# Retention and feed-forward in one program block, with norms by pairs of tiles and feed-forward weights finished inside the retention chunks

## The chip, the cores and the metric

The kernel runs on one core of a Trainium2 chip (trn2). The metric is the device time of that core in microseconds (us). The kernel before has a median of 1166.74 us over 3 runs (1164.79 to 1167.05).

## What is computed

The reference runs four post-norm sublayers over x of shape 1 x 1024 x 256, all in float32:

```
x = layernorm(x + retention(x))        # 8 heads of 32, chunks of 32
x = layernorm(x + ffn(x))              # 4-bit weights, LoRA rank 16
x = layernorm(x + attention(x))        # 32 query heads, 4 key/value heads, RoPE
x = layernorm(x + moe(x))              # 32 experts, top 4

ffn:  w_up   = ((q_up - 7.5) * scale_up).T ; w_down likewise, a scale per 64 inputs
      y1 = x @ w_up + b_up + x @ a_up @ b_up_lora ; x2 = relu(y1)
      y2 = x2 @ w_down + b_down + x2 @ a_down @ b_down_lora
```

The change touches only the first two sublayers: the retention and the feed-forward with a hidden width of 1024.

## The kernel before

TensorE is PE, VectorE is DVE, ScalarE is ACT, GpSimd is POOL and SyncE is SP. The kernel is written by hand: each engine has its own list of instructions, and the only order between engines is that of semaphores (`wait_ge`, `then_inc`). Nothing is scheduled by a planner. A stage is one `Block`; at its end all engines meet at a barrier.

**Split products.** Large products keep float32 accuracy by splitting each operand into a high part (rounded to `float32r`) and a low part (the rest). `split_matmul` (L53) issues three matmuls: high by high, low by high and high by low. So every operand needs a copy (the high part) and a subtraction (the low part).

**The token tile.** `x_tok` holds the 1024 tokens as 8 tiles of 128. `xT_h` and `xT_l` hold its transpose, split.

**`retention_stage`** works in chunks of 128 tokens (8 chunks, four of the reference's each). After the loads, PE makes queries and keys for all tokens (8 groups of 6 matmuls, `qkT`). Then, for chunk c, PE does in this order: the state update product (L350), queries times state (L359), scores times values (L362, in one bank with the one before), the scores of chunk c+1 (L335), and keys and values of chunk c+2 (`project`). DVE does for chunk c: masked scores `aT` (L436), bias of `kv` (L423), `kg` and `qgT` (L426, L429: two SBUF products with gains), `fresh` (L442), the residual into `x_tok` (L444), the state (L447, twice), the norm's statistics (L74), and one eighth of the feed-forward's dequantisation (`dequantise`, L239). The scores of the next chunk on DVE come behind all of this.

GpSimd meanwhile prepares operands that only the attention stage reads (`prepare_first`, L162 to L181: cosine and sine tables times norm weights, and the split of the first weights).

Behind the last chunk PE makes six of the eight LoRA products a times b (`lora`, L226 and L231), which are added to the dequantised weights. Then the norm (`Norm`): `dve_moments` for all 8 tiles, one reciprocal square root on GpSimd (L91, L93), `dve_scale` for all tiles (L85), and per tile two transposes on PE (L102), the high part on ACT (L112) and the low part on DVE (L117), through two PSUM banks.

**`ffn_stage`** begins with the last two LoRA products; then DVE adds LoRA to each of 8 weight pieces out of PSUM (L540), ACT copies the high part (L517) and DVE makes the low part (L533). The up product of one half of the tokens has 8 groups f of 6 matmuls; each is followed by bias and relu on DVE (L557), the high part on ACT (L522) and the low part on DVE (L548, two SBUF inputs). Then the down product: 4 token tiles of 24 matmuls, each followed by the residual (L564, L567) and the statistics (L74). The same for the second half, and the same `Norm` behind it, through four banks. SP clears the expert stage's result rows (8 MB, L1319) at this stage's start.

What sets the order around the change is therefore the text of the engine lists itself: a waiting instruction holds everything behind it on its engine.

```
            for c in range(NT):
                dve.wait_ge(score_mm, c + 1)
                dve.tensor_tensor(aT[...], ps[:, 2:6, 0:2 * P], decay[...], ALU.mult).then_inc(aT_done, 1)
                if c + 1 < NT:
                    keys_values(c + 1)
```

## Time and profile before

| | |
|---|---|
| median of 3 runs | 1166.74 us |
| the profiled execution, its own time | 1168.29 us |
| its span, from the first to the last instruction | 1166.3 us |
| mean granted PE clock over the span | 0.939 |
| PE busy | 1049.8 us (90%) |
| DVE busy | 788.7 us (68%) |
| ACT busy | 608.4 us (52%) |
| GpSimd busy | 577.3 us (50%) |
| retention: first PE matmul to the last chunk's | 10.84 to 83.48 us |
| between the last chunk and the first up product | 83.48 to 107.59 us |
| feed-forward products | 107.59 to 155.72 us |
| second norm, to the attention stage's first matmul | 155.72 to 165.72 us |

The times in the lower half are read from the timeline and count from the start of the span. The shares of the whole span say little about this change, since it touches the first 166 us alone. A granted clock of 1.00 is 2.4 GHz and one of 0.50 is 1.2 GHz. An instruction's record is some 0.08 us longer than its distance to the next one where an engine works without a gap, so a chain on one engine is summed by distances and a chain across engines by records.

### The profile page before, as it was taken

Reading aid. Unit: us, or ns where it says so; the run is one execution under the profiler, and the core shown is the slowest. Engines: PE = TensorE matmul, PEld = TensorE weight load, DVE = VectorE, ACT = ScalarE, POOL = GpSimd, SP = SyncE. Lnnn points to the kernel's source line nnn. Section 1 sums busy time; section 2 is a strip of 40 time slices with the busy share of each in tenths; the row PEclk is TensorE's granted clock in tenths of the full one; section 3 lists DMA queues with packets and bytes.
Section 4 is the critical chain, followed back from the end, with each engine's and each line's share of the span. In section 5 each row is a group of like instructions: output and inputs, shape, how many; then the busy total and the mean of one; then the engine's idle time right before and its main releaser. Section 6 shows DMA issues by size and latency. Waiting matters only on the chain. (4 is left out here: it accounts for less than half of the span.)

```text
span 1166.3 us, 23016 instructions
## 1 busy us (share of the span) xinstructions
PE 1049.8 (90%) x6380; PEld 914.3 (78%) x6380; DVE 788.7 (68%) x1851; ACT 608.4 (52%) x1777; POOL 577.3 (50%) x638
## 2 busy tenths in 40 slices
PE   6888976999999999899999989999999998679990
PEld 4765875888888888788888878888888887569980
DVE  2866755776767777576777657677776775455676
ACT  3003223665666666566666656666656664136541
POOL 0520015555567466556756655665656453145076
PEclk9875987999999999999999999999999999569995
DMA  9505310102002011200201220020010101189982
GB/s 284 143 1 178 107 55 1 28 20 73 20 19 57 27 20 32 63 20 19 62 22 20 45 50 20 19 64 19 20 28 20 28 20 28 47 297 401 403 279 85
DMA packets 55338, 91.71 MB, mean 79 GB/s; under 512 B 15104, under 2 KB 33536, under 8 KB 54048
## 3 DMA queue, kind: packets, MB, share of 16 engines
q1 hardware_dynamic: 41904, 72.40, 20.8%
q10 hardware_dynamic: 10224, 9.31, 2.3%
q0 software_dynamic: 3072, 8.39, 2.2%
q8 instruction: 58, 0.95, 0.4%
q14 instruction: 80, 0.66, 0.2%
HBM read 79.59 MB, written 18.74 MB: 84 GB/s over the span
## 5 line engine op out<-in xcount | busy, mean ns | idle before, releaser
L945 ACT ACTIVATE a_probs<-ps,a_nbias 128x128 f32<-128x128 f32 (+7 forms) x256 | 192.8, 753 | 156.2 <-DVE a_nbias L1059 154.9
L1059 DVE CUSTOM_DVE_ANT_0 ps<-ps,a_mask,a_nqrs 128x128 f32<-128x128 f32 (+7 forms) x256 | 206.8, 822 | 62.4 <-issue 38.0
L1071 DVE TENSOR_TENSOR a_pT_l<-ps,a_pT_h 128x512 fp32r<-128x512 f32 x288 | 185.2, 685 | 92.5 <-ACT a_pT_h L955 92.4
L817 POOL TENSOR_TENSOR a_qsum<-a_qrot 128x512 f32<-128x512 f32 x64 | 82.1, 1283 | 233.9 <-DVE a_qrot L709 233.9
L955 ACT ACTIVATE a_pT_h<-ps 128x512 fp32r<-128x512 f32 x288 | 159.8, 620 | 11.2 <-PE ps L1216 10.4
L1216 PE MATMUL ps<-ident,a_probs 128*128 128x128 f32 x1152 | 154.9, 274 | 4.7 <-DVE a_pT_l L1071 3.7
L55 PE MATMUL ps<-a_kT_h,a_qT_h 128*128 128x512 f32 (+3 forms) x384 | 132.8, 346 | 14.1 <-issue 4.7
L1216 PEld LDWEIGHTS ps<-ident,a_probs 128*128 128x128 f32 x1152 | 130.2, 140 | 18.0 <-DVE a_pT_l L1071 7.9
L56 PE MATMUL ps<-a_kT_l,a_qT_h 128*128 128x512 f32 (+3 forms) x384 | 133.6, 348 | 0.0
L57 PE MATMUL ps<-a_kT_h,a_qT_l 128*128 128x512 f32 (+3 forms) x384 | 133.3, 347 | 0.0
L55 PE MATMUL ps<-a_pT_h,a_v_h 128*128 128x512 f32 x288 | 126.2, 438 | 0.0
L56 PE MATMUL ps<-a_pT_l,a_v_h 128*128 128x512 f32 x288 | 113.8, 395 | 0.0
L57 PE MATMUL ps<-a_pT_h,a_v_l 128*128 128x512 f32 x288 | 113.8, 395 | 0.0
L831 POOL TENSOR_TENSOR a_oT<-a_oT,a_recip 128x512 f32<-128x512 f32 x64 | 99.5, 1555 | 17.1 <-ACT a_oT L992 11.7
L55 PEld LDWEIGHTS ps<-a_kT_h,a_qT_h 128*128 128x128 f32 x384 | 72.7, 189 | 34.6 <-issue 12.7
L842 POOL TENSOR_TENSOR a_oT_l<-a_oT,a_oT_h 128x512 fp32r<-128x512 f32 x64 | 85.1, 1329 | 9.6 <-POOL a_oT_h L838 7.9
L992 ACT ACTIVATE a_oT<-ps 128x512 f32<-128x512 f32 x64 | 38.4, 601 | 86.7 <-PE ps L57 86.1
L55 PE MATMUL ps<-a_wset_h,a_oT_h 128*128 128x256 f32 x256 | 77.9, 304 | 6.4 <-POOL a_oT_l L842 4.8
L56 PEld LDWEIGHTS ps<-a_kT_l,a_qT_h 128*128 128x128 f32 x384 | 72.8, 190 | 12.9
L923 ACT ACTIVATE a_square<-ps 128x128 f32<-128x128 f32 x256 | 67.0, 280 | 23.9 <-DVE a_qrot L709 23.1
L57 PEld LDWEIGHTS ps<-a_kT_h,a_qT_l 128*128 128x128 f32 x384 | 72.9, 190 | 8.5
L1039 DVE TENSOR_TENSOR a_qrot<-ps,a_cosw 128x512 f32<-128x512 f32 x64 | 44.1, 689 | 47.8 <-PE ps L57 36.3
(266 smaller groups left out, 2480.4 us busy)
## 6 DMA issues: line engine op xcount, KB each, us to landing
m_w<-in_m_w SPq DMA_DIRECT2D x63, 384.0 KB, 14.8
a_recip<-recip_rows SPq DMA_DIRECT2D x64, 256.0 KB, 3.7
a_wset<-in_a_wset SPq DMA_DIRECT2D x8, 1024.0 KB, 6.0
y_rows<-in_c_zero SPq DMA_DIRECT2D x1, 8064.0 KB, 27.6
y_rows<-m_yb ACTq DMA_DIRECT2D x63, 128.0 KB
r_xT<-in_xT SPq DMA_DIRECT2D x1, 1024.0 KB, 5.7
x_tok<-in_x SPq DMA_DIRECT2D x1, 1024.0 KB, 9.5
f_quant<-in_f_up_q SPq DMA_DIRECT2D x1, 1024.0 KB, 12.0
```

Of the source, the lines that this page charges most:

```text
L55: pe.matmul(out, w_h, x_h, start=start, stop=False)
L56: pe.matmul(out, w_h, x_l, start=False, stop=False)
L57: return pe.matmul(out, w_l, x_h, start=False, stop=stop)
L817: pool.tensor_tensor(qsum[:], qrot[:, 0, :], qrot[:, 1, :], ALU.add).then_inc(q_sum, 1)
L831: pool.tensor_tensor(oT[:].rearrange("p (h q) -> p h q", h=SET), oT[:].rearrange("p (h q) -> p h q", h=SET), recip[:].rearrange("p (q h) - ...
L842: pool.tensor_tensor(oT_l[:, s % 2, :], oT[:], oT_h[:, s % 2, :].bitcast(F32), ALU.subtract)\
L923: act.activation(square[:, s % 2, h, :], ps[:, 4, h * HD:(h + 1) * HD], ACT.Square, accum_out=qss[:, s % 2, h:h + 1]).then_inc(q_sq, 1)
L945: act.activation(probs[:, s % 2, h, 0:L], score_bank(s, h), ACT.Exp, scale=-1.0, bias=nbias[:, s % 2, h:h + 1], accum_out=total[:, s % 2, ...
L955: act.activation(pT_h[:, u % FBUF, :], turn_bank(("p", s, kt)), ACT.Copy).then_inc(pT_hi, 1)
L1059: dve.tensor_tensor_reduce(out=score_bank(s, hh), in0=score_bank(s, hh), in1=mask[:, S - L:S], scale=nqrs[:, s % 2, hh:hh + 1], scalar=-MA ...
L1071: dve.tensor_tensor(pT_l[:, u % FBUF, :], turn_bank(("p", s, kt)), pT_h[:, u % FBUF, :].bitcast(F32), ALU.subtract).then_inc(pT_lo, 1)
L1216: end = pe.transpose(turn_bank(("p", s, kt))[:, h * P:(h + 1) * P], probs[:, s % 2, h, kt * P:(kt + 1) * P], ident)
```

## The change

It does six things, all in the first two sublayers.

1. **One block.** `retention_stage` and `ffn_stage` become `first_stages`; the barrier between them goes. The up weights' split lies where the attention stage later keeps its second weight set, and `aT` lies over the dead `xT`.
2. **LoRA early and in the chunks.** The four LoRA operands are loaded from ACT's queue, first of all. PE makes four products before anything else and one in each of chunks 3 to 6. ACT copies them out of PSUM (`lora_w`).
3. **Gains on GpSimd.** `kg` and `qgT` move from DVE to GpSimd, `state` has two buffers, and DVE's order in a chunk is new: the state before the residual.
4. **Weights in the chunks.** GpSimd adds LoRA to the dequantised weights (`weights_full`) and makes the low parts (`weights_low`), ACT the high parts (`weights_hi`). `prepare_first` comes behind them.
5. **Norms by pairs.** `PairNorm` makes moments tile by tile, the reciprocal square root for two tiles, and transposes two tiles into one bank. Pairs 0 to 2 of the first norm are done in chunks 3 to 7, pair 3 within the first up products. Of the second norm, pairs 0 and 1 lie in the second half of the feed-forward.
6. **The clearing DMA** is issued by SP behind the loads, at the start.

The core of the diff:

```diff
+    def pool_rstd(self, pool, p):
+        cols = slice(2 * p, 2 * p + 2)
+        pool.wait_ge(self.s_mv, 2 * p + 2)
+        pool.tensor_scalar(self.var[:, cols], self.mv[:, cols, 1], LN_EPS, None, ALU.add).then_inc(self.s_rstd, 1)
+        pool.wait_ge(self.s_rstd, 2 * p + 2)
+        pool.tensor_tensor(self.rstd[:, cols], self.var[:, cols], self.power[:, cols], ALU.pow).then_inc(self.s_rstd, 1)
+    def tensor(self, pe, p):
+        pe.wait_ge(self.s_x, 2 * p + 2)
+        for j in range(2):
+            for k in range(KD):
+                last = pe.transpose(self.bank(p)[:, k, j * P:(j + 1) * P], self.x[:, 2 * p + j, k * P:(k + 1) * P],
+                                    self.ident)
+        last.then_inc(self.s_tr, 1)
...
         @block.tensor
         def _(pe):
+            pe.wait_ge(ffn.lora_loaded, 16 * 4)
+            for n in range(EARLY):
+                ffn.lora(pe, ps[:, 2 + n, :], n)
             pe.wait_ge(wqk_lo, 1)
...
             for c in range(NT):
-                pe.wait_ge(kg_done, c + 1)
                 pe.wait_ge(kv_done, 2 * c + 2)
+                if c in LATE:
+                    ffn.lora(pe, ps[:, c % 2, :], LATE[c])
...
-                pe.wait_ge(aT_done, c + 1)
                 if c >= 1:
                     pe.wait_ge(out_done, c)
                 for g in range(2):
-                    pe.matmul(ps[:, 6, g * P:(g + 1) * P], qgT[:, c % 2, g, :], state[:, g, :],
+                    pe.matmul(ps[:, 6, g * P:(g + 1) * P], qgT[:, c % 2, g, :], state[:, c % 2, g, :],
                               start=(g == 0), stop=False, skip_group_check=True)
+                pe.wait_ge(aT_done, c + 1)
...
+            gains(0)
+            for c in range(NT):
+                if c + 1 < NT:
+                    gains(c + 1)
+                if c in (2, 4, 6):
+                    rnorm.pool_rstd(pool, c // 2 - 1)
+                if c >= 1:
+                    weights_full(c - 1)
+                if 2 <= c < 6:
+                    weights_low(c - 2)
+            rnorm.pool_rstd(pool, 3)
+            weights_full(7)
+            for n in range(4, 8):
+                weights_low(n)
             operands.prepare_first(pool)
-            norm.pool(pool)
+            for p in range(4):
+                fnorm.pool_rstd(pool, p)
...
+                    dve.wait_ge(state_mm, c + 1)
+                    dve.tensor_tensor(fresh[:], ps[:, 7, 0:D], blockdiag[:], ALU.mult).then_inc(fresh_done, 1)
...
+                else:
+                    rnorm.dve_lo(dve, 0)
+                    rnorm.dve_lo(dve, 1)
+                ffn.dequantise(dve, c)
+                if c in (3, 5, 7):
+                    rnorm.dve_scale(dve, c - 3)
+                    rnorm.dve_scale(dve, c - 2)
                 dve.wait_ge(out_mm, c + 1)
                 dve.tensor_tensor(x_tok[:, c, :], ps[:, 6, 0:D], x_tok[:, c, :], ALU.add).then_inc(out_done, 1)
...
+                    if n == 1:
+                        rnorm.dve_scale(dve, 6)
+                        rnorm.dve_scale(dve, 7)
+                    if n == 4:
+                        rnorm.dve_lo(dve, 3)
+                    if th == 1 and f >= FT - ROWS_Q:
+                        fnorm.dve_scale(dve, f - (FT - ROWS_Q))
```

Three places show how the lists now stand. First GpSimd. In the kernel before it prepares the attention's operands (`a_...`) during the chunks, then waits for the moments:

```order
L169 TENSOR_TENSOR a_cosw<-a_cosw,a_normw 128x1024 [waits a_const_loaded,r_loaded]
L169 TENSOR_TENSOR a_sinw<-a_sinw,a_normw 128x8x64 x2
L169 TENSOR_TENSOR a_cosw<-a_cosw,a_normw 128x1024
L169 TENSOR_TENSOR a_sinw<-a_sinw,a_normw 128x8x64 x2
L171 CAST a_wkv_h<-a_wkv 128x512 [waits a_wkv_loaded]
L173 TENSOR_TENSOR a_wkv_l<-a_wkv,a_wkv_h 128x512 [waits a_wkv_hi]
...
L91 TENSOR_SCALAR rn_var<-rn_mv 128x8 [waits rn_mv_done]
L93 TENSOR_TENSOR rn_rstd<-rn_var,rn_power 128x8 [waits rn_rstd_done]
```

Now it does the retention's gains (`r_kg`, `r_qgT`) and the feed-forward's weights (`f_scale` is the dequantised weight, `a_wset_h` and `a_wset_l` its split) in the chunks. The place is chunk 3's turn, and then the passage from the last chunk to the attention's tables:

```order
L560 TENSOR_TENSOR r_kg<-r_kv,r_kgain 128x256 [waits r_state_mm,r_kv_done]
L565 TENSOR_TENSOR r_qgT<-r_qkT,r_qgain 128x256 [waits r_out_mm]
L571 TENSOR_TENSOR f_scale<-f_lora_w,f_scale 128x512 [waits f_lora_done,f_w_scaled]
L575 TENSOR_TENSOR a_wset_l<-f_scale,a_wset_h 128x512 [waits r_w_hi]
...
L207 TENSOR_SCALAR rn_var<-rn_mv 128x2 [waits rn_mv_done]
L209 TENSOR_TENSOR rn_rstd<-rn_var,rn_power 128x2 [waits rn_rstd_done]
L571 TENSOR_TENSOR f_scale<-f_lora_w,f_scale 128x512 [waits f_lora_done,f_w_scaled]
L575 TENSOR_TENSOR f_w1l<-f_scale,f_w1h 128x512 [waits r_w_hi] x4
L169 TENSOR_TENSOR a_cosw<-a_cosw,a_normw 128x1024 [waits a_const_loaded]
```

The tables moved from beside the chunks to beside the up products, behind four weight pieces that wait for ACT.

Second PE, from the last chunk to the first up product. Before:

```order
L359 MATMUL ps<-r_state,r_qgT 128x128 [waits r_aT_done,r_out_done,r_state_done,r_qg_done]
L359 MATMUL ps<-r_state,r_qgT 128x128
L362 MATMUL ps<-r_kv,r_aT 128x32 x8
L226 MATMUL ps<-f_lora_b,f_lora_a 128x512 [waits r_aT_done,f_loaded]
L226 MATMUL ps<-f_lora_b,f_lora_a 128x512 x3
L231 MATMUL ps<-f_lora_b,f_lora_a 128x256 x4
L102 MATMUL ps<-ident,x_tok 128x128 [waits rn_x_done,r_out_done]
...
L483 UNCONDITIONAL_BRANCH [waits barrier_Pool_Activation_PE_DVE_SP_release]
L231 MATMUL ps<-f_lora_b,f_lora_a 128x256 x4
L55 MATMUL ps<-xT_h,f_w0h 128x512 [waits f_w_lo]
```

In the change, from the transposes of pairs 0 and 1 ahead of the last chunk's output to the first up product:

```order
L224 MATMUL ps<-ident,x_tok 128x128 [waits rn_x_done,f_lora_done,r_kv_done]
L224 MATMUL ps<-ident,x_tok 128x128 x3
L224 MATMUL ps<-ident,x_tok 128x128 [waits rn_x_done]
L224 MATMUL ps<-ident,x_tok 128x128 x3
L446 MATMUL ps<-r_state,r_qgT 128x128 [waits r_state_done,r_out_done,r_qg_done,r_kv_done]
...
L450 MATMUL ps<-r_kv,r_aT 128x32 [waits r_aT_done]
L450 MATMUL ps<-r_kv,r_aT 128x32 x7
L224 MATMUL ps<-ident,x_tok 128x128 [waits rn_x_done,r_fresh_done]
L224 MATMUL ps<-ident,x_tok 128x128 x3
L55 MATMUL ps<-xT_h,a_wset_h 128x512 [waits rn_lo_done,r_w_lo]
```

The LoRA products, the barrier and the waits for all eight tiles are gone from between the last chunk's products and the first `xT_h` matmul; the transposes of pair 2 stand there.

Third DVE in the up products, where the lines L663 (bias and relu) and L654 (low part of the hidden values) alternate. In the first half it now also has tiles 6 and 7 of the first norm and their low part, in the second half the scaling of the second norm's first four tiles (the last rows are one of these):

```order
L235 TENSOR_TENSOR xT_l<-ps,xT_h 128x2x256 [waits rn_hi_done]
L663 TENSOR_SCALAR f_hid<-ps,f_b_up 128x512 [waits r_up_mm] x2
L654 TENSOR_TENSOR f_hid_l<-f_hid,f_hid_h 128x512 [waits r_hid_hi]
L214 TENSOR_SCALAR x_tok<-x_tok,rn_mv,rn_rstd 128x256 [waits rn_rstd_done] x2
...
L663 TENSOR_SCALAR f_hid<-ps,f_b_up 128x512 [waits r_hid_lo,r_up_mm]
L654 TENSOR_TENSOR f_hid_l<-f_hid,f_hid_h 128x512 [waits r_hid_hi]
L235 TENSOR_TENSOR xT_l<-ps,xT_h 128x2x256 [waits rn_hi_done]
...
L654 TENSOR_TENSOR f_hid_l<-f_hid,f_hid_h 128x512 [waits r_hid_hi]
L214 TENSOR_SCALAR x_tok<-x_tok,fn_mv,fn_rstd 128x256 [waits fn_rstd_done]
L663 TENSOR_SCALAR f_hid<-ps,f_b_up 128x512 [waits r_hid_lo,r_up_mm]
L654 TENSOR_TENSOR f_hid_l<-f_hid,f_hid_h 128x512 [waits r_hid_hi]
```

Before, L557 and L548 alternated there with nothing between.

## Rows read from the trace of the kernel before

**Rows 1.** Busy time by stretch; columns: us, each engine's busy us (instructions), PE clock, DMA share, GB/s.
```profile
10.84:16.07 5.23, 5.23 (x13) 4.10 (x14) 2.42 (x3) 1.63 (x2) 0.00 (x0) 1.00 1.10 364
16.07:24.44 8.37, 8.37 (x38) 6.78 (x36) 0.00 (x0) 4.12 (x6) 0.00 (x0) 1.00 1.05 264
24.44:83.48 59.04, 47.95 (x370) 42.37 (x368) 43.96 (x83) 0.69 (x1) 20.50 (x17) 0.86 0.37 92
83.48:107.59 24.11, 18.66 (x41) 10.07 (x40) 14.63 (x40) 6.78 (x14) 2.02 (x3) 0.50 0.24 86
107.59:120.68 13.09, 13.09 (x49) 10.44 (x49) 11.86 (x19) 5.20 (x10) 0.00 (x0) 0.85 0.99 315
120.68:155.72 35.04, 34.85 (x241) 32.10 (x239) 21.96 (x42) 6.21 (x10) 0.00 (x0) 1.00 0.19 60
155.72:165.72 10.00, 3.91 (x16) 3.09 (x17) 7.20 (x26) 3.06 (x8) 1.94 (x3) 0.68 0.00 0
```

**Rows 2.** Timeline of PE, one undisturbed chunk; columns: start us, us, instruction [idle before].
```profile
35.54 0.68 PE L359 MATMUL ps<-r_state,r_qgT 128*128 128x128 f32 x4 [0.90 <-DVE r_aT L436]
36.06 1.87 PE L362 MATMUL ps<-r_kv,r_aT 128*128 128x32 f32 x16
37.86 0.73 PE L335 MATMUL ps<-r_qkT 32*128 32x128 f32 x16
...
40.01 0.61 PE L350 MATMUL ps<-r_kv,r_kg 128*128 128x128 f32 x4
41.23 0.68 PE L359 MATMUL ps<-r_state,r_qgT 128*128 128x128 f32 x4 [0.62 <-DVE r_aT L436]
```

**Rows 3.** Timeline of DVE in chunks 1 to 3 and in the first norm.
```profile
38.31 0.60 DVE L447 SCALAR_TENSOR_TENSOR r_state<-r_state,r_chunk_gain,r_fresh 128x128 f32<-128x128 f32 x2
...
39.17 0.67 DVE L239 SCALAR_TENSOR_TENSOR f_scale<-f_quant,f_scale 128x512 f32<-128x512 int32 x1
39.76 1.22 DVE L436 TENSOR_TENSOR r_aT<-ps,r_decay 128x1024 f32<-128x1024 f32 x1
...
43.66 0.42 DVE L444 TENSOR_TENSOR x_tok<-ps,x_tok 128x256 f32<-128x256 f32 x1 [1.02 <-PE ps L362]
44.00 2.77 DVE L447 SCALAR_TENSOR_TENSOR r_state<-r_state,r_chunk_gain,r_fresh 128x128 f32<-128x128 f32 x2
...
47.03 1.41 DVE L239 SCALAR_TENSOR_TENSOR f_scale<-f_quant,f_scale 128x512 f32<-128x512 int32 x1
...
88.14 2.67 DVE L85 TENSOR_SCALAR x_tok<-x_tok,rn_mv,rn_rstd 128x256 f32<-128x256 f32 x8 [2.13 <-POOL rn_rstd L93]
```

**Rows 4.** Timeline of GpSimd in the chunks and the first norm.
```profile
42.97 2.37 POOL L169 TENSOR_TENSOR a_cosw<-a_cosw,a_normw 128x1024 f32<-128x1024 f32 x1 [41.93 <-DMA a_normw<-in_a_normw]
45.30 2.59 POOL L169 TENSOR_TENSOR a_sinw<-a_sinw,a_normw 128x512 f32<-128x512 f32 x2
...
54.10 1.27 POOL L173 TENSOR_TENSOR a_wkv_l<-a_wkv,a_wkv_h 128x512 fp32r<-128x512 f32 x1
...
86.44 1.67 POOL L93 TENSOR_TENSOR rn_rstd<-rn_var,rn_power 128x8 f32<-128x8 f32 x1
```

**Rows 5.** Timeline of PE behind the last chunk: the LoRA products.
```profile
83.48 7.19 PE L226 MATMUL ps<-f_lora_b,f_lora_a 16*128 16x512 f32 x8
90.47 3.62 PE L231 MATMUL ps<-f_lora_b,f_lora_a 16*128 16x256 f32 x8
```

**Rows 6.** DMA issues of the first 180 us: KB each, median us from issue to landing.
```profile
f_lora_a<-in_f_down_a SPq DMA_DIRECT2D x1, 64.0 KB, 12.8
...
r_bqk<-in_r_bqk SPq DMA_DIRECT2D x1, 2.0 KB, 5.5
```

**Rows 7.** Timeline of SP's first DMA issues.
```profile
1.75 0.47 SPq L287 DMA_DIRECT2D r_bqk<-in_r_bqk  x1
```

**Rows 8.** Timeline of DVE in the up products of the feed-forward's second half.
```profile
139.90 0.75 DVE L557 TENSOR_SCALAR f_hid<-ps,f_b_up 128x512 f32<-128x512 f32 x1
140.56 0.68 DVE L548 TENSOR_TENSOR f_hid_l<-f_hid,f_hid_h 128x512 fp32r<-128x512 f32 x1
```

More of the change, by code:

```diff
@@ L230, in lora @@
                 row = 2 * (n - 4) + j
-                last = pe.matmul(ps[:, n, j * D:(j + 1) * D], self.lora_a[1][:, row * P:(row + 1) * P],
+                last = pe.matmul(bank[:, j * D:(j + 1) * D], self.lora_a[1][:, row * P:(row + 1) * P],
                                  self.lora_b[1][:], start=True, stop=True)
@@ L268, in retention_stage @@
+        sb = lambda n, s, dt=F32: ctx.enter_context(nc.sbuf_tensor(f"f_{n}", s, dt))
+        w, b_up, b_down, piece = ffn.scale, ffn.b_up, ffn.b_down, ffn.piece
+        w_h = [operands.wset_h[:, 1, :, :], sb("w1h", [P, FT, D], F32R)]
+        w_l = [operands.wset_l[:, 1, :, :], sb("w1l", [P, FT, D], F32R)]
+        hid = sb("hid", [P, 2, HALF])
+        hid_h = sb("hid_h", [P, FT, HALF], F32R)
+        hid_l = sb("hid_l", [P, FT, HALF], F32R)
         qk_loaded, loaded = sem("qk_loaded"), sem("loaded")
@@ L385, in _, with lora_copy, weights_hi @@
                 act.activation(xT_h[:, :, cols], xT[:, :, cols], ACT.Copy).then_inc(xT_hi, 1)
+            def lora_copy(n, bank):
+                act.wait_ge(ffn.lora_mm, n + 1)
+                if n >= EARLY:
+                    act.wait_ge(w_full, n - EARLY + 1)
+                act.activation(ffn.lora_w[:, n % EARLY, :], bank, ACT.Copy).then_inc(ffn.lora_done, 1)
+            def weights_hi(n):
+                act.wait_ge(w_full, n + 1)
+                act.activation(piece(n, w_h), piece(n, w), ACT.Copy).then_inc(w_hi, 1)
+            for n in range(EARLY):
+                lora_copy(n, ps[:, 2 + n, :])
             act.wait_ge(loaded, 16 * N_LOADS)
@@ L392, in _ @@
                                bias=bqk[:, f:f + 1]).then_inc(qkT_done, 1)
-            norm.scalar_hi(act)
+            for c in range(1, NT - 1):
+                if c in LATE:
+                    lora_copy(LATE[c], ps[:, c % 2, :])
+                if c - 1 < 4:
+                    weights_hi(c - 1)
+            for p in range(3):
+                rnorm.scalar_hi(act, p)
+            act.wait_ge(up_mm, 1)
+            for n in range(NHALF * FT):
+                act.wait_ge(relu_done, n + 1)
+                if n >= FT:
+                    act.wait_ge(down_mm, ROWS_Q)
+                act.activation(hid_h[:, n % FT, :], hid[:, n % 2, :], ACT.Copy).then_inc(hid_hi, 1)
+                if n < 4:
+                    weights_hi(4 + n)
+                if n == 3:
+                    rnorm.scalar_hi(act, 3)
+            for p in range(4):
+                fnorm.scalar_hi(act, p)
         @block.gpsimd
@@ new lines, in _ @@
+                    if c >= 1:
+                        dve.wait_ge(out_mm, c)
+                    for g in range(2):
+                        last = dve.scalar_tensor_tensor(out=state[:, (c + 1) % 2, g, :], in0=state[:, c % 2, g, :],
+                                                        scalar=chunk_gain[:, g:g + 1],
+                                                        in1=fresh[:, g * P:(g + 1) * P], op0=ALU.mult, op1=ALU.add)
+                    last.then_inc(state_done, 1)
+                else:
+                    rnorm.dve_lo(dve, 0)
+                    rnorm.dve_lo(dve, 1)
@@ L443, in _ @@
+                ffn.dequantise(dve, c)
+                if c in (3, 5, 7):
+                    rnorm.dve_scale(dve, c - 3)
+                    rnorm.dve_scale(dve, c - 2)
                 dve.wait_ge(out_mm, c + 1)
                 dve.tensor_tensor(x_tok[:, c, :], ps[:, 6, 0:D], x_tok[:, c, :], ALU.add).then_inc(out_done, 1)
-                dve.wait_ge(fresh_done, c + 1)
-                for g in range(2):
-                    last = dve.scalar_tensor_tensor(out=state[:, g, :], in0=state[:, g, :],
-                                                    scalar=chunk_gain[:, g:g + 1],
-                                                    in1=fresh[:, g * P:(g + 1) * P], op0=ALU.mult, op1=ALU.add)
```

330 lines of the change are left out of this document (177 added, 153 removed).

## The prediction

> **What bounds the kernel now.** I read the busy times by stretch first, then the timelines of the engines in each stretch. The change touches only the first 166 us. [Rows 1] cuts them at the first matmul, the chunks, the gap behind them, the up and down products and the second norm. The gap (83.48 to 107.59) is 24.1 us without an up or down product, all at a granted clock of 0.50. The chunks take 59.0 us, of which PE is busy 48.0 and DVE 44.0. The products (48.1 us) are PE's. The second norm is 10.0 us with PE busy 3.9.
>
> In an undisturbed chunk [rows 2] PE comes round in 5.7 us (35.54 to 41.23) and waits 0.6 to 0.9 us of it for the masked scores L436. DVE reaches them only behind residual, state, statistics and dequantisation. PE's own work is 0.52 + 1.80 for the output, 2.15 for scores and next keys and values, 0.6 for the state product: 5.1 us.
>
> The second thing to see is GpSimd's effect on DVE [rows 3, 4]. The two L447 take 0.60 us at 38.31, before GpSimd works, and 2.77 at 44.00, while L169 runs. L239 takes 0.67 at 39.17 and 1.41 at 47.03: GpSimd's record ends at 47.9, and 0.6 later L239 ends. L444 at 43.66 runs beside L169 and keeps its 0.42; it has one input in PSUM. So a DVE instruction with two SBUF inputs waits until the running GpSimd instruction has ended. The change puts more GpSimd work beside exactly such instructions, so this price enters twice.
>
> **The change part by part.** The sum is made against the profiled execution: span 1166.3, own time 1168.29, which is 1.5 us above the median of 1166.74. I take the difference over to the median.
>
> *Start: +4.* PE now makes four LoRA products before its first matmul, at 10.84 now. Their loads are ACT's first four issues. SP's third, at 1.75, lands 5.5 us later [rows 6, 7]; the fourth of ACT at about 2.25 would land at 7.75. Four products of 512 columns take 7.19 us at the low clock [rows 5], so the first projection starts at 14.95: +4.1. Ends: 0, if they finish under the wait for the operands; +11.4, if the last load takes the 12.8 us that one of them takes now [rows 6]. SP's own queue is four small loads shorter, and the clearing DMA goes out behind everything that is needed; both at nothing, since each load on that queue lands well before its new reader.
>
> *Chunks: -8.4.* DVE's turn loses `kg` and `qgT` and gets moments: scores 1.14, `kv` 0.67, `fresh` 0.34, state 0.52, dequantisation 0.60, residual 0.34, statistics 0.43, own hand-offs 0.4, together 4.45 us (distances between starts, [rows 3]). Masked scores now come right behind residual and statistics, so PE's wait for them mostly goes. Then the waits for GpSimd. One 512-wide GpSimd sum is 1.24 us (L173 at 54.10, [rows 4]); a 256-wide one I put at 0.7, a little over half. The two state instructions fall beside the gains: 0.7 a turn. Dequantisation falls beside `weights_full`, I judge, in every second turn (two weight sums stand there): 1.24, else 0.15. Four scalings add 1.3. From the first masked scores to the last: 7 x 4.45 + 7 x 0.73 + 3 x 1.39 + 1.3 = 41.7 us. Before it two projections and scores (3.6), behind it scores and output (3.1): 48.4. The sum for the undisturbed turn now gives 5.3 against 5.7 measured, so I add 0.27 a chunk: 50.6 against 59.0. PE needs 5.1 a turn, and 6.0 in the four with a LoRA product at full clock, so it is not the bound by much. Ends: 45 us with no such wait (-14), 62 us if both state instructions and dequantisation wait in every turn (+3). `kg` on GpSimd costs the chain nothing: it is ready some 3 us before PE asks.
>
> *Gap: -22.9.* Six LoRA products (10.8 us), the norm of 8 tiles, the barrier, two more products and four weight pieces lie between the last output and the first up product. Pairs 0 and 1 are done by then and the up weights are ready from the chunks. What is left is two scalings and four transposes: 1.2 us. Upper end 3 us, if DVE is late with them.
>
> *Products: +8.8.* Now the first 48 matmuls take 13.09 us, against 48 x 0.2325 at full clock (8.37 us for the projections' last 36, [rows 1]): PE should arrive warm, -1.9. Into the up products go six scalings and one low part on DVE (2.6) and two transposed pairs on PE (1.1). DVE is as tight as PE there, 0.75 + 0.68 a group [rows 8] against 1.40, so all of it counts: +3.7. Then the waits: L654, today's L548, has two SBUF inputs. Beside the first half's eight of them GpSimd has a `weights_full`, four `weights_low`, two cosine tables at 2.25 and two sine tables at 1.25 [rows 4]: 13.2 us of instructions. On average half of one is left when DVE asks: +6, and +1 in the second half. Ends: 0, and 14 if each waits for a whole one. In the down products DVE idles, which hides them. Late next would be GpSimd itself: its tables (20.5 us busy, [rows 1]) begin some 11 us behind the first up product and end near 36, and DVE wants the second norm's first root near 40.
>
> *Second norm: -4.1.* Only two tiles are left behind the last down product: sum, statistics and aggregate 1.1, root 1.0 (8 columns take 1.67, [rows 4]; for two I take half), two scalings 0.8, transposes at the low clock 1.2, high and low part 1.5, barrier 0.3: 5.9 against 10.0.
>
> Sum: 4.0 - 8.4 - 22.9 + 8.8 - 4.1 = -22.6. 1166.74 - 22.6 = 1144.1 us.
>
> **Two rules weighed.** In [rows 1] the clock stays at 0.50 through 24.1 us of which PE is busy 18.7, 10.8 of it LoRA products without a gap [rows 5]: matmuls of 16 rows did not raise it. The Trainium skill, page "TensorE: Matmul & The Clock Gate", Part 1, says that sustained matmul activity releases the throttle. By that rule the early LoRA products would hand a warm clock to the projections; the trace disagrees, and I follow it.
>
> The scaling L85 has one SBUF tensor and takes 0.33 us for 256 columns [rows 3], as much as a two-input instruction. The Trainium skill, page "SBUF — State Buffer", section "Who interferes with whom", says that a `tensor_scalar` from SBUF to SBUF can enter a two-port mode and then also blocks against GpSimd. No run here shows L85 beside GpSimd; its pace speaks against the fast mode.
>
> **The rivals.**
> - *GpSimd is out of the way* (its instructions fall where DVE reads PSUM): the products lose 1.8 instead of 8.8: 1137 us. For it: DVE has many single-input instructions. Against it: 44.00 and 47.03 above, and GpSimd now works without a gap. 0.10.
> - *The start or the clock is worse*: loads late by some 4 us, or the clock falls in the chunks as it did before (mean 0.86, [rows 1]), about 3 us each time: 1150 us. For it: the chunks keep the mix of short products beside which it fell. Against it: PE waits less. 0.18.
> - *LoRA products warm the clock*: the last piece at half price (-0.9) and the projections' first 12 matmuls at 0.2325 us instead of the 0.436 of the first stretch (5.23 us, [rows 1], though its clock column reads 1.00; -2.4): 1140.8 us. 0.05.
> - *The scalings block too*: eight to ten of them at 0.5: +4.3, 1148.4 us. 0.06.
> - *Slower*: the LoRA products, beside which the clock stayed at 0.50 [rows 1, 5], now stand in the chunks, and the clock falls there and does not come back. PE's chunk work of some 45 us at full clock becomes up to 90, 39 more than my 50.6: 1183 us. It decides once over 60% of the chunks run at the low clock. Against it: [rows 1] has 0.86 with idle gaps that the change mostly closes. 0.03.
>
> **How the numbers follow.** The forecast has 0.58 and stands at 1144. The range 1137 to 1152 takes in the first four rivals and the unknown waits for about half their width; late loads together with a fallen clock, full waits and the slow rival lie outside. A measurement tells 0.2% (2.3 us) from no change. Every case but the last is faster by far more: faster 0.96, same 0.01, slower 0.03.
>
> **What would show it.** Right: first projection matmul near 15 us; last chunk's output ending near 79; the first up product within 2 us of it; L654 at 1 to 2 us where `a_cosw` and `a_sinw` are made; attention's first matmul near 143. Wrong: an up product that starts 5 us behind the chunks (late weights), L654 at 0.68 throughout, a low clock in the chunks, or DVE waiting for the second norm's root in the up products.

## The result and the profile after

The changed kernel has a median of 1147.70 us over 4 runs (1146.96 to 1149.97); the kernel before, on the same chip, 1166.87 us. The ratio is 0.9843, 95% interval 0.9825 to 0.9861: 19.2 us less, forecast 22.6. The profiled execution took 1147.5 us, its span is 1145.7 us and its mean clock 0.950 (before 1168.29, 1166.3 and 0.939).

The busy times by stretch, cut as in [rows 1]: projections, chunks, gap, products, second norm; then the two halves of the chunks' middle.

```profile
15.90:29.37 13.47, 13.47 (x49) 10.74 (x49) 1.43 (x2) 6.35 (x9) 0.00 (x0) 1.00 1.08 264
29.37:82.71 53.34, 51.59 (x389) 42.90 (x387) 41.39 (x81) 6.69 (x11) 28.24 (x32) 0.87 0.81 235
82.71:83.66 0.95, 0.39 (x5) 0.41 (x5) 0.92 (x4) 0.00 (x0) 0.00 (x0) 1.00 0.00 0
83.66:142.34 58.68, 49.80 (x305) 43.94 (x304) 44.83 (x75) 14.36 (x24) 32.29 (x29) 0.97 0.00 1
142.34:147.75 5.41, 1.09 (x9) 0.64 (x7) 3.12 (x7) 1.19 (x2) 0.96 (x3) 0.93 0.00 0
...
48.75:61.63 12.88, 12.88 (x54) 9.88 (x53) 7.04 (x14) 1.86 (x3) 6.00 (x6) 0.50 1.01 327
61.63:73.82 12.19, 12.19 (x102) 10.01 (x101) 9.56 (x18) 1.83 (x3) 9.83 (x11) 1.00 0.60 187
```

Three things are to be seen. The gap has gone from 24.1 to 0.95 us. In the chunks PE is busy for 51.6 of 53.3 us, where it was 48.0 of 59.0. And over the 12.9 us of the sixth row the granted clock is 0.50: they carry 54 matmul records, the 12.2 us behind them 102.

The costliest group of PE in the chunks (31 to 83 us); the last column is all the idle time that PE had before it:

```profile
L450 PE MATMUL ps<-r_kv,r_aT 128*128 128x32 f32 x128 | 17.0, 290 | 1.8 <-DVE r_aT L624 1.8
```

PE waited 1.8 us in eight chunks, where it used to wait 0.6 to 0.9 us in each undisturbed one [rows 2] and 11 us in all (busy 47.95 of 59.04, [rows 1]).

The timeline of PE at the start. The first row answers to [rows 5], but stands ahead of the projections:

```profile
8.78 7.19 PE L287 MATMUL ps<-f_lora_b,f_lora_a 16*128 16x512 f32 x8 [8.78 <-DMA f_lora_b<-in_f_down_b]
15.90 0.80 PE L55 MATMUL ps<-xT_h,r_wqk_h 128*128 128x512 f32 x1
16.49 0.63 PE L56 MATMUL ps<-xT_l,r_wqk_h 128*128 128x512 f32 x1
...
20.74 0.40 PE L57 MATMUL ps<-xT_h,r_wqk_l 128*128 128x512 f32 x1
20.97 0.39 PE L55 MATMUL ps<-xT_h,r_wqk_h 128*128 128x512 f32 x1
```

The LoRA products take their 7.19 us, and the first ten matmuls behind them still come 0.43 us apart, the later ones 0.23. (The clock column of the first row above reads 1.00 for them too, as it does for the first stretch of [rows 1]; the pace says that they ran at the low clock.)

In the products, DVE:

```profile
87.41 0.68 DVE L654 TENSOR_TENSOR f_hid_l<-f_hid,f_hid_h 128x512 fp32r<-128x512 f32 x1
88.01 2.63 DVE L214 TENSOR_SCALAR x_tok<-x_tok,rn_mv,rn_rstd 128x256 f32<-128x256 f32 x2
...
97.91 1.59 DVE L654 TENSOR_TENSOR f_hid_l<-f_hid,f_hid_h 128x512 fp32r<-128x512 f32 x1
...
101.98 3.67 DVE L654 TENSOR_TENSOR f_hid_l<-f_hid,f_hid_h 128x512 fp32r<-128x512 f32 x2
...
124.94 0.41 DVE L214 TENSOR_SCALAR x_tok<-x_tok,fn_mv,fn_rstd 128x256 f32<-128x256 f32 x1
```

GpSimd beside it:

```profile
87.42 3.07 POOL L575 TENSOR_TENSOR f_w1l<-f_scale,f_w1h 128x512 fp32r<-128x512 f32 x2 [0.91 <-ACT f_w1h L517]
...
98.91 3.43 POOL L169 TENSOR_TENSOR a_sinw<-a_sinw,a_normw 128x512 f32<-128x512 f32 x2
102.30 2.80 POOL L169 TENSOR_TENSOR a_cosw<-a_cosw,a_normw 128x1024 f32<-128x1024 f32 x1
```

And PE behind the scalings at 88.01, then behind the pair at 101.98:

```profile
90.78 0.63 PE L224 MATMUL ps<-ident,x_tok 128*128 128x128 f32 x4 [2.67 <-DVE x_tok L214]
...
105.70 0.39 PE L55 MATMUL ps<-f_w1h,f_hid_h 128*128 128x256 f32 x1 [2.14 <-DVE f_hid_l L654]
...
106.25 0.41 PE L55 MATMUL ps<-f_w1h,f_hid_h 128*128 128x256 f32 x1
...
109.45 0.28 PE L55 MATMUL ps<-f_w1h,f_hid_h 128*128 128x256 f32 x1
```

The low parts wait for the tables, as [rows 3, 4] had it. So does the scaling: the pair at 88.01 ends at 90.64, 0.15 us behind GpSimd's record, and takes 1.9 us more than where GpSimd is idle (0.73 for the pair at 55.75). PE stands still for 2.67 us behind the scalings and 2.14 us behind the low parts, and then 17 matmuls of 256 columns come 0.21 us apart instead of 0.12.

### The profile page after: what moved, and what is told of

Its sections match the earlier page's. It is cut to its first block and busy times, and to the rows that moved or that the text cites. A ratio compares the mean times of both kernels' runs of the same rounds, so it can differ in the third digit from the quotient of the medians.

```text
span 1145.7 us, 22999 instructions
## 1 busy us (share of the span) xinstructions
PE 1042.1 (91%) x6376; PEld 908.3 (79%) x6376; DVE 778.5 (68%) x1808; ACT 610.5 (53%) x1777; POOL 614.0 (54%) x681
## 5 line engine op out<-in xcount | busy, mean ns | idle before, releaser
L1074 ACT ACTIVATE a_pT_h<-ps 128x512 fp32r<-128x512 f32 x288 | 159.7, 619 | 11.4 <-PE ps L1335 10.5
L56 PEld LDWEIGHTS ps<-a_kT_l,a_qT_h 128*128 128x128 f32 x384 | 72.8, 190 | 12.9
L1158 DVE TENSOR_TENSOR a_qrot<-ps,a_cosw 128x512 f32<-128x512 f32 x64 | 44.1, 689 | 48.8 <-PE ps L57 36.8
## 6 DMA issues: line engine op xcount, KB each, us to landing
x_tok<-in_x SPq DMA_DIRECT2D x1, 1024.0 KB, 10.4
```

The costliest lines, as they stand in the source:

```text
L56: pe.matmul(out, w_h, x_l, start=False, stop=False)
L1074: act.activation(pT_h[:, u % FBUF, :], turn_bank(("p", s, kt)), ACT.Copy).then_inc(pT_hi, 1)
```

## The experiments

One profile of each kernel gives the places below (us; the chunks from the first masked scores to the last output's end; the last low part is that of the second norm). The ratio is that of the medians, with the kernel before run on the same chip.

| kernel | first projection | chunks | first up product | last low part | span | ratio to before (95%) |
|---|---|---|---|---|---|---|
| before | 10.84 | 28.18 to 83.55 | 107.59 | 165.40 | 1166.3 | 1 |
| changed (after) | 15.90 | 33.12 to 82.71 | 83.66 | 147.41 | 1145.7 | 0.9843 (0.9825 to 0.9861) |
| after_again | 16.43 | 33.51 to 78.70 | 80.01 | 148.15 | 1144.5 | 0.9841 (0.9810 to 0.9872) |
| e1_tables_down | 15.87 | 32.81 to 78.60 | 79.54 | 139.92 | 1133.0 | 0.9774 (0.9752 to 0.9796) |
| e2_lora_after | 10.73 | 32.02 to 81.59 | 82.53 | 146.27 | 1143.4 | 0.9867 (0.9833 to 0.9901) |
| e3_late_small | 15.98 | 32.41 to 79.50 | 80.48 | 145.68 | 1147.0 | 0.9833 (0.9809 to 0.9858) |
| e4_gains_dve | 16.09 | 32.62 to 81.39 | 82.33 | 146.06 | 1143.4 | 0.9804 (0.9774 to 0.9834) |
| e5_tables_behind_roots | 16.19 | 33.53 to 84.22 | 84.45 | 151.94 | 1148.2 | 0.9837 (0.9804 to 0.9871) |
| e6_before_tables_down | 10.76 | 28.14 to 73.13 | 97.17 | 155.09 | 1154.2 | 0.9917 (0.9891 to 0.9943) |
| e7_combined | 11.08 | 32.65 to 75.87 | 76.82 | 137.64 | 1134.4 | 0.9791 (0.9751 to 0.9832) |
| e7_again | 10.65 | 31.69 to 75.54 | 76.49 | 137.88 | 1136.9 | 0.9769 (0.9734 to 0.9804) |
| e8_scale_gpsimd | 10.90 | 32.49 to 75.68 | 76.63 | 135.09 | 1138.4 | 0.9800 (0.9770 to 0.9829) |
| e8_again | 10.85 | 33.18 to 83.27 | 83.50 | 142.25 | 1144.3 | 0.9782 (0.9757 to 0.9807) |
| e9_gains_gpsimd | 10.64 | 32.87 to 79.75 | 80.69 | 138.68 | 1135.7 | 0.9774 (0.9751 to 0.9796) |

Behind the last low part the program is the same in all of them, yet the rest of the span is 993.1 to 1003.3 us (before 1000.9). So a difference of 2 or 3 us is read from the stages, not from the total.

### The tables out of the up products

```diff
-            operands.prepare_first(pool)
-            for p in range(4):
+            pool.wait_ge(hid_lo, FT)
+            operands.prepare_first(pool)
+            for p in range(2):
                 fnorm.pool_rstd(pool, p)
+            pool.wait_ge(hid_lo, 2 * FT)
+            operands.prepare_weights(pool)
+            for p in range(2, 4):
+                fnorm.pool_rstd(pool, p)
```

`prepare_first` keeps only the tables here, `prepare_weights` has the rest of it.

> GpSimd makes the cosine and sine tables only after DVE's last low part of the first half, and the split of the attention's first weights only after the last low part of the second half. Theory (GpSimd's instructions hold up DVE's two-input ones): in the changed kernel the three L654 groups beside the tables (97.91, 100.27, 101.98) take 3.55 us more than 0.68 each, and PE, after waiting 2.14 us for them, runs 17 matmuls of 256 columns at 0.215 instead of 0.119 us (1.6 us). All of it should go: 5.2 us off, about 1142.5 us against the changed kernel's 1147.7, and L654 at 0.68 from 96 us on. Rival (the added scalings and transposes are what makes the products longer): no gain, 1147 to 1148. Second rival (the tables then hold up the second norm's roots): the down products or the second half's scalings wait for fn_rstd, 1148 to 1152.

DVE's timeline in the variant, at the place of 101.98:

```profile
93.78 0.68 DVE L661 TENSOR_TENSOR f_hid_l<-f_hid,f_hid_h 128x512 fp32r<-128x512 f32 x1
...
96.69 1.47 DVE L661 TENSOR_TENSOR f_hid_l<-f_hid,f_hid_h 128x512 fp32r<-128x512 f32 x2
```

Measured: 1138.24 us median. From the first relu to the first of the second half it takes 27.69 us (81.23 to 108.92) against 32.56 (85.34 to 117.90): 4.9 less, as the theory said: 3.4 us of the low parts' waits lay beside the tables, and 1.6 us was the clock. Two low parts still wait 1.1 us between them, for GpSimd's weight pieces. The roots are not late. The last low part comes 7.5 us earlier; of the rest, 3.8 us lie in chunks that are the same as in the change and had less of the low clock, and 1.5 us go the other way in the second half, where the clock stood at 0.50 from 122.5 to 125.9, as it did not in the change.

### The early LoRA products behind the projections

```diff
-            pe.wait_ge(ffn.lora_loaded, 16 * 4)
-            for n in range(EARLY):
-                ffn.lora(pe, ps[:, 2 + n, :], n)
             pe.wait_ge(wqk_lo, 1)
...
+            pe.wait_ge(ffn.lora_loaded, 16 * 4)
+            for n in range(EARLY):
+                ffn.lora(pe, ps[:, 2 + n, :], n)
             pe.wait_ge(wkv_lo, 1)
```

Their loads move from ACT's queue to SP's, behind the retention's; ACT's copies of them stand behind the bias copies.

> The LoRA loads go behind the retention's loads on SP's queue, and the four early LoRA products behind the eight projections instead of ahead of them. Theory (the start lost 5.06 us because the products run at the low clock and the operand loads came 1.8 us later): the first projection starts at about 10.9 again, the four products cost about 1.0 us each at full clock (a late one takes 1.13), so 5.0 - 4.0 = 1 us is gained: 1146.6. Rival A (the LoRA products of 16 rows pull the clock down): they take 7.2 us and the projections of keys and values behind them run at twice their time: 1150 or more. Rival B (ACT's copies of them delay the bias copies or the first scores): the first scores wait for the copies, 1148 to 1149.

PE's timeline in the variant:

```profile
24.57 3.70 PE L287 MATMUL ps<-f_lora_b,f_lora_a 16*128 16x512 f32 x8
28.20 0.50 PE L55 MATMUL ps<-r_wkv_h,xT_h 128*128 128x512 f32 x1
```

The first projection is at 10.73 again and the products cost 3.7 us instead of 7.2; behind them the clock is still full. The last low part comes 1.1 us earlier, as expected. The total can't show so little: the median is 1148.39 us, but the four times are 1145.2, 1145.4, 1151.4 and 1152.0.

### Small late LoRA products

```diff
-            for j in range(2):
-                row = 2 * (n - 4) + j
-                last = pe.matmul(bank[:, j * D:(j + 1) * D], self.lora_a[1][:, row * P:(row + 1) * P],
-                                 self.lora_b[1][:], start=True, stop=True)
+            row = 2 * (n - 4)
+            last = pe.matmul(bank[:, 0:32], self.lora_a[1][:, row * P:(row + 1) * P],
+                             self.lora_b[1][:, 0:32], start=True, stop=True)
```

> Each of the four LoRA products in the chunks is one matmul of 32 columns instead of two of 256, so the feed-forward's down weights lack most of their LoRA part. It asks what the low clock between 50.35 and 61.6 us of the changed kernel comes from, and whether PE is the bound in those turns. Theory (the clock falls beside the mix of short matmuls and waits, as it did twice in the kernel before, and the LoRA products have no part in it): the fall stays, and only PE's 0.9 us a product goes where PE is the bound, 1 to 3 us: 1145 to 1147. Rival (the LoRA products bring the fall): no low clock in the chunks, 5 us more off: 1140 to 1142. If DVE is the bound of the turn and the fall stays: 1147.5.

Three stretches of its chunks (columns as in [rows 1]; the clock is the third from the right):

```profile
46.80:49.00 2.20, 2.20 (x20) 1.68 (x15) 2.13 (x5) 0.04 (x1) 2.20 (x3) 0.50 0.92 323
59.80:64.80 5.00, 5.00 (x33) 3.85 (x33) 3.75 (x8) 1.21 (x2) 4.34 (x6) 0.66 1.10 337
73.80:78.00 4.20, 4.20 (x36) 3.91 (x35) 3.49 (x6) 1.20 (x2) 1.27 (x1) 0.60 0.00 0
```

The clock falls three times, each time shortly, with only one matmul of 32 columns left of each LoRA product. So it is not the LoRA products that bring a fall. The chunks are 47.1 us long and the median is 1146.35 us. PE's wait in the chunks grows from 1.8 to 3.1 us:

```profile
L449 PE MATMUL ps<-r_kv,r_aT 128*128 128x32 f32 x128 | 15.6, 276 | 3.1 <-DVE r_aT L623 3.1
```

So a part of what was taken from PE comes back as waiting for DVE: the two are close.

Whether the LoRA products make a fall longer isn't told by this, since the length also differs between executions of one kernel (below).

### The gains back on DVE

```diff
                     keys_values(c + 1)
+                    gains(c + 1)
                     dve.wait_ge(state_mm, c + 1)
```

`gains` moves as it stands from GpSimd's list to DVE's.

> The gains kg and qgT go back from GpSimd to DVE, right behind the bias of kv. Theory (DVE's chain sets the turn): DVE gets 2 x 0.34 us a turn, and since both have two SBUF inputs they wait for GpSimd's weight sums in the turns that have them, so the chunks grow by 7 x 0.68 + 4 x 0.7, 5 to 8 us: 1153 to 1156. Rival (PE is the bound: busy 20.49 of the 21.1 us from 61.6 on): 0 to 2 us: 1148 to 1150.

PE's group with its idle time, then DVE in one turn beside GpSimd's sums:

```profile
L450 PE MATMUL ps<-r_kv,r_aT 128*128 128x32 f32 x128 | 17.1, 290 | 0.8 <-DVE r_aT L622 0.8
```

```profile
44.49 0.96 DVE L609 TENSOR_TENSOR r_kg<-r_kv,r_kgain 128x256 f32<-128x256 f32 x1
45.37 1.49 DVE L614 TENSOR_TENSOR r_qgT<-r_qkT,r_qgain 128x256 f32<-128x256 f32 x1
...
47.23 0.61 DVE L634 SCALAR_TENSOR_TENSOR r_state<-r_state,r_chunk_gain,r_fresh 128x128 f32<-128x128 f32 x2
```

My theory falls. The chunks take 48.8 us against 49.6, with the low clock for 13.7 us of them in both profiles (53.5 to 67.1 here, 48.0 to 61.7 in the change), and the median is 1143.95 us, not 1153. PE waits for DVE 0.8 us in all. DVE has 5.1 us more to do (15 gains of 0.34), and in the turns with GpSimd's sums the gains themselves wait (0.96 and 1.49). But the state pair stands at 0.61 again, where five of seven took 1.08 to 2.41 in the change. Above all PE, and not DVE, sets the turn.

### The tables beside the second half

```diff
-            operands.prepare_first(pool)
-            for p in range(4):
+            for p in range(2):
                 fnorm.pool_rstd(pool, p)
+            operands.prepare_first(pool)
+            operands.prepare_weights(pool)
+            for p in range(2, 4):
+                fnorm.pool_rstd(pool, p)
```

> GpSimd makes the second norm's first two roots first and only then the attention's tables and split weights, which so fall beside the up products of the second half and their four scalings L214, that GpSimd leaves alone in the changed kernel (0.41 us each). Theory (DVE's instructions with only SBUF operands wait for GpSimd, the scaling among them): some of the four L214 take 0.6 to 2 us, L654 of the second half 0.9 to 2.5, L663, which reads PSUM, keeps 0.75; the first half gets 4 to 5 us shorter and the second half as much longer, so about 1147 against 1147.7 (1144 to 1150). Rival (the 2.63 us of the pair at 88.01 had another reason, such as its new place behind the low part): L214 stays at 0.41 beside the tables. A second rival for the time: PE has slack in the second half, so that only the gain of the first half counts: 1142 to 1143.

GpSimd, and DVE beside it:

```profile
120.80 2.84 POOL L169 TENSOR_TENSOR a_cosw<-a_cosw,a_normw 128x1024 f32<-128x1024 f32 x1
123.60 2.99 POOL L169 TENSOR_TENSOR a_sinw<-a_sinw,a_normw 128x512 f32<-128x512 f32 x2
```

```profile
121.49 0.75 DVE L668 TENSOR_SCALAR f_hid<-ps,f_b_up 128x512 f32<-128x512 f32 x1
122.16 2.03 DVE L659 TENSOR_TENSOR f_hid_l<-f_hid,f_hid_h 128x512 fp32r<-128x512 f32 x1
124.11 1.35 DVE L216 TENSOR_SCALAR x_tok<-x_tok,fn_mv,fn_rstd 128x256 f32<-128x256 f32 x1
125.38 0.74 DVE L668 TENSOR_SCALAR f_hid<-ps,f_b_up 128x512 f32<-128x512 f32 x1
```

The four scalings, 0.41 each in the changed kernel, take 1.35, 0.69, 0.69 and 0.69. L668 is a `TENSOR_SCALAR` too, with its source in PSUM, and stays at 0.75. So a scaling from SBUF to SBUF does wait for GpSimd. From the first relu to the first of the second half it is 28.13 us (4.4 less), from there to the last sum 32.6 (8.1 more). Not all of this is waiting: the clock was low from 93.0 to 96.4 and from 127.1 to 137.4. The median is 1149.22 us.

### The kernel before, with the tables moved

```diff
-            operands.prepare_first(pool)
             norm.pool(pool)
...
         def _(pool):
+            pool.wait_ge(hid_lo, FT)
+            operands.prepare_first(pool)
+            pool.wait_ge(hid_lo, 2 * FT)
+            operands.prepare_weights(pool)
             norm.pool(pool)
```

> The kernel before, with one thing changed: GpSimd makes the tables and split weights in the feed-forward, the tables behind the first half's last low part, the split weights behind the second half's. Nothing else of the change is in it. Theory (a good part of what the chunks gained is that GpSimd's tables left them, not that DVE has fewer instructions): DVE's instructions in the chunks of the kernel before take 8.1 us more than their shortest form beside GpSimd; with PE's slack of some of it, 6 to 8 us go and nothing comes in the down products: ratio to the kernel before 0.993 to 0.995. Rival (the chunks are bound by PE and by the clock, the waits are hidden): 0.998 to 1.000. Second rival (the clock no longer falls where PE waited 3 us for DVE): another 3 to 4 us off, 0.990.

DVE's timeline where [rows 3] had 2.77 and 1.41, and then the chunks as a stretch:

```profile
43.92 0.60 DVE L448 SCALAR_TENSOR_TENSOR r_state<-r_state,r_chunk_gain,r_fresh 128x128 f32<-128x128 f32 x2
...
44.78 0.67 DVE L241 SCALAR_TENSOR_TENSOR f_scale<-f_quant,f_scale 128x512 f32<-128x512 int32 x1
```

```profile
24.41:73.13 48.72, 41.87 (x370) 36.95 (x368) 35.79 (x83) 0.69 (x1) 0.00 (x0) 0.97 0.46 111
```

Every turn is 5.7 us, the chunks are 10.4 us shorter, and nothing comes back: the last low part is 10.3 earlier, the ratio 0.9917, 9.7 us of 1166. That lies between the theory (0.993 to 0.995) and the second rival (0.990), and the interval takes in both. PE's busy time in this row and in that of [rows 1] parts the 10.3 us: it was idle 4.2 us less, and the same 370 matmuls kept it busy 6.1 us less (41.87 against 47.95), at a clock of 0.97 instead of 0.86. The clock's part is not one profile's chance alone: over whole executions the mean clock was 0.937 to 0.942 in the six of this kernel and 0.929 to 0.937 in the eleven of the kernel before. Why the clock fell less is not shown.

### A better version

**Combined.** e1, e2 and e4 in one:

> Three of the variants in one: tables and split weights behind the low parts, early LoRA products behind the projections with their loads on SP's queue, and the gains on DVE. Measured apart they gave ratios of 0.9774, 0.9867 and 0.9804 to the kernel before, against 0.9843 of the change. If they add up (0.9774 with 1 us off for the LoRA products and 0 to 4 us for the gains): 0.973 to 0.977. Rival (the gain of the gains on DVE was only a clock that fell less): no better than 0.977.

> The combined variant once more. Its first six times lay in two groups (1135.7 to 1140.0, and 1148.3 and 1149.3). Theory (the first stages are the same each time and the rest of the program varies with the clock): the second norm's last low part again ends between 137 and 142 us; 0.975 to 0.981. Rival (it has a slower course of its own in the chunks): that end is beyond 145 us in this profile.

Its chunks as a stretch, with no low clock at all, and PE's idle time in them:

```profile
28.82:75.87 47.05, 45.72 (x389) 38.42 (x388) 43.91 (x96) 6.54 (x11) 16.94 (x17) 1.00 0.93 271
```

```profile
L453 PE MATMUL ps<-r_kv,r_aT 128*128 128x32 f32 x128 | 15.6, 276 | 1.3 <-DVE r_aT L629 1.3
```

From the first masked scores to the last output that is 43.2 us. The chunks of the change would take about the same at full clock; an estimate from the turns that ran at full clock in after, after_again and e9 is 43.4. The median is 1139.62 us, then 1139.26. The ratios of 0.9791 and 0.9769 are no better than that of e1 alone (0.9774), so the expected sum of the three gains isn't shown in the total.

**Pair 3 scaled on GpSimd**, on top of it:

```diff
             rnorm.pool_rstd(pool, 3)
+            rnorm.pool_scale(pool, 6)
+            rnorm.pool_scale(pool, 7)
             weights_full(7)
...
-                    if n == 1:
-                        rnorm.dve_scale(dve, 6)
-                        rnorm.dve_scale(dve, 7)
```

> The combined variant with, in addition, the scalings of tiles 6 and 7 of the first norm on GpSimd, ahead of its last weight pieces, instead of on DVE between the low parts. Theory (the pair costs DVE 0.73 us and 1.9 us of waiting for GpSimd's weight sums, and DVE is as tight as PE in the up products): 2 to 2.6 us less than the combined variant. Rival (GpSimd's last four low parts come later by the two scalings, and the down products wait for them, or PE waits for the transposes of pair 3): 0 to 2 us more than the combined variant. Second rival (the wait moves to the low part that is then beside those sums): the same within 0.7 us.

> The combined variant with pair 3 scaled on GpSimd once more. In its first profile the second norm's last low part ended at 135.1 us, 2.5 us before that of the combined variant, yet the span was 4 us longer, and in the attention stage DVE stood 8.0 and 8.2 us with nothing to wait for at two turns of the loop (442 and 649 us), against 5.1 to 6.5 in nine other profiles. Theory (this stall belongs to the kernel, since its instruction lists have other lengths): again about 8 us at both places, and the time no better than the combined variant's. Rival (chance of one execution): 5 to 6.5 us this time, and 2 to 3 us less than the combined variant: ratio 0.973 to 0.977.

From the first relu to the first of the second half it takes 25.28 us against 28.13: 2.85 less, and 25.58 against 27.92 in the second pair of profiles. The combined variant had some low clock in that stretch both times. Against e1, which had none, it is 2.4 less. The stretch in e1, in the combined variant and here (columns as in [rows 1]):

```profile
81.23:108.92 27.69, 23.89 (x149) 20.80 (x148) 21.87 (x35) 7.63 (x13) 17.46 (x12) 1.00 0.01 1
78.51:106.64 28.13, 25.33 (x149) 21.97 (x148) 20.77 (x35) 7.62 (x13) 17.45 (x12) 0.94 0.01 1
78.31:103.59 25.28, 24.00 (x149) 20.88 (x148) 20.11 (x34) 7.56 (x13) 20.92 (x14) 1.00 0.01 1
```

The total shows none of it (1143.12, then 1142.67); in the second profile the clock was low in the chunks as well (50.1 us). DVE's timeline at a turn of the attention stage's loop:

```profile
441.89 0.69 DVE L1168 TENSOR_TENSOR a_qrot<-ps,a_cosw 128x512 f32<-128x512 f32 x1 [7.97 <-issue]
```

DVE stands 7.97 and 8.19 us there at the two turns, 7.81 and 7.52 in the second profile; in all other kernels it is 5.1 to 6.5. Both profiles of this kernel have it, so it seems to belong to it. The rest of the span behind the last low part is 1003.3 and 1002.1 us, the longest of all. At about 2.3 us at each of two turns the stall would take back more than the 2.85; that it is what lengthens the rest is argued, not shown.

**The same with the gains on GpSimd:**

> As the variant with pair 3 scaled on GpSimd, but with the gains kg and qgT on GpSimd, as in the change. Theory (PE is the bound of the chunks; it was idle for 1.3 us of them in the combined variant and 1.8 us in the change, so where the gains are made doesn't matter): the chunks take 43 to 44 us where the clock is full, as in the two variants with the gains on DVE (43.2), and the time is within 2 us of theirs. Rival (GpSimd's gains hold up DVE's state instructions, 1.1 us each instead of 0.62, and PE waits for that): 45 us or more at full clock.

The median is 1140.36 us, ratio 0.9774, and the stall is 5.4 and 5.6 us. Its chunks took 46.9 us, with the low clock for 6.8 us (58.8 to 65.6), so their length at full clock was not measured as a whole. From the first masked scores to the output of chunk 3, where both had the full clock, it is 20.1 us against 20.0 in the combined variant: where the gains are made hardly matters. The median is within 1.1 us of those of the combined variant and 2.8 us of that with pair 3 scaled on GpSimd. Against the changed kernel on the same chip (0.9841, 0.9810 to 0.9872) it is faster, the intervals don't meet. Of e1, e7 and e9 none can be told to be the best.

**The changed kernel again:**

> The changed kernel once more, unaltered, beside the variants. It asks whether the low clock in its chunks (13 us of it, from 48.9 us on) is the kernel's or the execution's, and how much the rest of the program varies. Theory (the fall comes and goes between executions of the same chunks): another profile has it at another place, in another length or not at all, and the chunks, from the first masked scores to the last output (49.6 us in the first profile), take 43 to 50 us. Rival (it belongs to the order of the work): again about 13 us from 48 to 49 us on. Ratio to the kernel before 0.982 to 0.986.

```profile
29.79:78.70 48.91, 46.90 (x389) 39.16 (x387) 42.38 (x81) 6.69 (x11) 28.82 (x32) 0.97 0.84 253
80.01:143.10 63.09, 55.02 (x304) 48.50 (x303) 44.90 (x74) 14.35 (x24) 32.38 (x29) 0.87 0.00 1
```

The same chunks take 48.9 us instead of 53.3, with a clock of 0.97 instead of 0.87; the low clock now lies in the products, 63.1 us instead of 58.7. So where and how long the clock falls differs between executions of one kernel, while the end came out nearly the same: the last low part is at 148.15 here and at 147.41 in the first profile. The median is 1146.39 us.

## Why the prediction was right, and where it was not

The time lies in the range, and the largest term, the gap, came by its mechanism. Two steps were wrong, what bounds the chunks and whether the scaling waits; the clock's price was mis-sized. That the chunks still came near is luck in part.

- **Start, +4**: measured +5.06. The products take 7.19 us as forecast, but the last load's landing lets them start at 8.78, a microsecond late. The projections' first matmuls were hardly faster for them (13.47 us for all 48, before 13.60). The rule that I set aside, of the Trainium skill's page "TensorE: Matmul & The Clock Gate", Part 1, would have had them faster; for these products of 16 rows the trace does not bear it out.
- **Chunks, -8.4**: measured -5.7 (53.34 against 59.04), then -10.1. The step that failed is "PE needs 5.1 a turn, and 6.0 in the four with a LoRA product at full clock, so it is not the bound by much", with a sum made of DVE's steps. PE is the bound: 1.8 us idle, and e4 put 5.1 us of work back on DVE at no loss. The turn with a LoRA product is 6.1 us (61.63 to 67.73). The number came near because both engines need about as much: some 43 us at full clock against 44.8 from my sum of DVE's steps, ahead of the 0.27 a chunk that I added. What I had as a rival, the fallen clock, came in the first profile at about 6 us (49.6 against 43.2), twice the price I gave it. And the gain is not what I said it was: e6 gets 10.4 us in the chunks by moving the tables and weight splits alone, 6.1 us of it in PE's busy time. The rest of the change then puts the work of the old gap there.
- **Gap, -22.9**: measured -23.2 (0.95 us left against 1.2).
- **Products, +8.8**: measured +10.5 (58.68 against 48.13), and +15.0 in the second profile, where the clock fell in the products (0.87). The low parts waited 4.4 us for GpSimd in the first half (four by 0.20 to 0.91, and the pair by 3.67 less 1.47), forecast 6, and none in the second, forecast 1. The failed step is the scaling, whose pace I took as a sign that it doesn't wait: the pair at 88.01 lost 1.9, and e5 and e8 show the mechanism by putting GpSimd beside it and taking the pair away. Third, the clock fell behind PE's wait and cost 1.6 us more, which no term of the forecast had. It fell there, during that wait or within 0.5 us of its end, in all five profiles with the tables beside the first half (after, after_again, e2, e3, e4), and not there in e1, e5, e7, e8 and e9. The Trainium skill's page "SBUF — State Buffer", section "Who interferes with whom", has the `tensor_scalar` from SBUF to SBUF among those that can block against GpSimd. I held the scaling's pace against it, though the trace of the kernel before had no such case. The runs agree with the page that it blocks; at 0.33 us a scaling, the pace that I took for the ordinary one, no run shows which mode it ran in.
- **Second norm, -4.1**: measured -4.6 (5.41 against 10.00).

The sum is -18.0 us at the second norm's last low part. The other 1 to 3 us of the measured difference lie in the rest of the program, whose length varies by more.

"Late next" was not late: GpSimd's roots came at 120.2, wanted at 124.9. Of the signs, the last output was to end near 79 and ended at 82.71, the attention's first matmul was to come near 143 and came at 147.75, and a low clock in the chunks, which I had named as a sign of being wrong, did come. The slower rival did not: the clock came back.

## What to carry to other kernels

Before work is moved to GpSimd, list what DVE does at that time with all its operands in SBUF: here those with two inputs and the scalings waited for GpSimd's current one, while the norm's statistics did not. The best place for GpSimd's long tables is where DVE reads PSUM or idles. Moving those calls gave the kernel before half of what the whole change gave, and took another 4.9 us from the changed one's products. When both engines of a pipeline need nearly the same time a turn, add up the second one as carefully as the first, since freeing the wrong one brings little (e3) and loading the other costs nothing (e4).
